# Decoder layer with a routed feed-forward: four shared groups ahead of the routed tiles, and an accumulating DMA in place of the gather of expert outputs

## The chip, the cores and the metric

The kernel is one program on one core of a Trainium2 chip. The core has five instruction streams that run side by side and meet at semaphores: TensorE (PE, matmuls, with its weight loads as PEld), VectorE (DVE), ScalarE (ACT), GpSimd (POOL) and SyncE (SP), which here issues DMAs only. The metric is the device time of one execution in microseconds, from the first to the last instruction on the core and what lies around it.

## The reference, cut to what matters

One decoder layer in float32 on 16 sequences of 128 tokens, 256 wide: a differential self-attention, a grouped cross-attention, then a mixture-of-experts feed-forward, each followed by a residual and a layer norm without weights.

```
x = layernorm(x + attn(x))
x = layernorm(x + xattn(x, ctx, ctx))
x = layernorm(x + ffn(x))
# ffn, T = 2048 tokens, E = 8 experts, top 2, hidden 640, 2 shared experts
scores = sigmoid(xt @ w_router.T)
topk_w, topk_i = top_k(scores, 2);  topk_w /= sum(topk_w)
out  = sum over the 2 chosen experts of topk_w * (silu(xt @ wg.T) * (xt @ wu.T)) @ wd.T
out += sum over the 2 shared experts of          (silu(xt @ sg.T) * (xt @ su.T)) @ sd.T
```

## The kernel before, in words

Every float32 matmul is made of three float16 products (high x high, high x low, low x high). The 2048 tokens are 16 blocks of 128, and `x_all` holds all of them in SBUF, a block in 256 columns.

**First block, attention.** A software pipeline runs over the 16 blocks. `pipeline` (L236 and the lines around it) writes out the iterations up to 4 and from 15 on, and runs 5 to 14 as a loop with a register as block number on each engine. SP prefetches input blocks, loads the shared experts' weight pieces, and fills the DRAM table `xs` (39 x 128 rows) with zeros once (L293). `load_x2` copies a finished block into a small buffer, from which `route_T` makes the router's logits.

**Second block, `experts`.** It has shared groups and routed tiles.

- A shared group is 4 blocks (512 tokens). Its 10 steps (2 experts x 5 slices of 128 hidden units) each do `group_up` on PE (12 matmuls by 512 tokens), tanh on ACT (L1236), two products on DVE (L1384, L1387), a float16 high part on ACT (L1241), the low part on DVE (L1392) and `group_down` on PE. After a group `add_group` (L1417) adds the sum in PSUM to `x_all`. It must wait until that group's tokens were scattered (`f_scat`), and PE's first `group_down` of the next group waits for it (`f_gy`).
- Besides, steps load and split the routed experts' 24 weight pieces (640 KB each, two staging halves in `wst`): `split_high` on ACT (L208) and `split_low` on DVE in two halves (L215). Eight pieces fall in each of groups 0, 1 and 2; in group 0 they stand in steps 2 to 9.
- Group 0 also carries the routing arithmetic on DVE, which ends with the slots `sl` of the 4096 (token, choice) pairs. POOL then scatters the rows of `x_all` into `xs` with 32 indirect DMAs (L1187), block after block, both choices of a block in turn.
- A routed tile is 128 rows of `xs`, all of one expert; there are 39. A tile has two halves of up products (`tile_up`), transposes of the hidden values (`h_T`), and 15 matmuls down (`down`). ACT copies the result out (`y_out`, L1270) and SP stores it in the DRAM table `ys` (L1159). SP loads tiles from `xs` two ahead (L1154).
- Groups 0, 1 and 2 come ahead of the tiles, group 3 (`flip=1`) behind them. During group 3 POOL gathers from `ys` the two expert rows of every token, 32 indirect DMAs (L1212) into a ring in `wst`. DVE weighs and adds them (`weigh`, L1399) and takes mean and variance (`spread`, L1408, L1409), POOL the reciprocal root by `power` (L1196 to L1205) for 4 blocks at a time, ACT normalises (`norm`, L1262) and SP stores 4 blocks at a time (L1172).

Of the kernel before, what the change touches and what calls it, by code (L numbers as in the profile page):

```python
# [43 lines left out]
ROWS = TILES * P  # L44

# [21 lines left out]
def build(nc, a, out):  # L67
    ctx = ExitStack()
    sems = ExitStack()
    with sems, ctx:  # L70
# [7 lines left out]
        x_all = sb("x_all", [P, B, E])  # L78
        wst = sb("wst", [P, 2, PW])
        wsh = sb("wsh", [P, NSH, 3, 2, PW], F16)  # L80
        xin = sb("xin", [P, G, E])
# [7 lines left out]
        zero = sb("zero", [P, E])  # L89
# [67 lines left out]
        A.x2 = sb("a_x2", [P, E])  # L157
        A.x2t_hi, A.x2t_lo = sb("a_x2t_hi", [P, EC, P], F16), sb("a_x2t_lo", [P, EC, P], F16)
        A.s_rdve = sem("a_rdve")
        A.s_x2in = sem("a_x2in")  # L160
# [33 lines left out]
        s_zero = sem("s_zero")  # L194
        s_wst = [sem("s_wst0"), sem("s_wst1")]
        s_xwhi, s_xwlo = sem("s_xwhi"), sem("s_xwlo")
        xs = nc.dram_tensor("xs", (ROWS, E), F32, kind="Internal").ap()
        ys = nc.dram_tensor("ys", (ROWS, E), F32, kind="Internal").ap()

# [20 lines left out]
        def pipeline(eng, body):  # L220
# [15 lines left out]
            with eng.Fori(5, B - 1) as b:  # L236
                body(b, 1, 1, 1, 1, 1, 2)
# [18 lines left out]
        def _(sp):  # L256
# [17 lines left out]
            def load_x2(r):  # L274


                sp.wait_ge(x2_ready, r + 1)
                sp.dma_start(A.x2[:], x_all[:, bass.ds(r, 1), :].rearrange("p o c -> p (o c)")
                             ).then_inc(A.s_x2in, 16)

            load_x(1)
            sp.dma_start(x_all[:], xv).then_inc(s_x, 16)
# [5 lines left out]
            for b in range(2, 6):  # L288
                load_x(b)
                if b == NSH * 3 // 2:  # L290

                    sp.wait_ge(s_pset, 11)
                    sp.dma_start(xs.rearrange("(n p) c -> p n c", p=P),  # L293
                                 zero[:].unsqueeze(1).to_broadcast([P, TILES, E])).then_inc(s_zero, 16)
# [4 lines left out]
            with sp.Fori(5, B - 1) as b:  # L299
                load_x(b + 1)  # L300
                load_x2(b - 4)
# [447 lines left out]
        def _(pe):  # L749
# [146 lines left out]
            def route_T(r):  # L896

                if type(r) is int:
                    pe.wait_ge(x2_ready, r + 1)
                    x2 = x_all[:, r, :]  # L900
                else:
                    pe.wait_ge(A.s_x2in, 16 * r)
                    x2 = A.x2[:]
# [114 lines left out]
        experts(nc, a, out, ctx, sems, ps, x_all, wst, wsh, lg, id16, id32, xin, xs, ys,  # L1018
# [3 lines left out]
def experts(nc, a, out, ctx, sems, ps, x_all, wst, wsh, lg, id16, id32, xin, xs, ys,  # L1022
# [13 lines left out]
    def sem(name):  # L1036
# [33 lines left out]
    RG = 2 * PW // (2 * E)  # L1070
    ring = wst[:].rearrange("p k n -> p (k n)")[:, 0:2 * RG * E].rearrange(
        "p (k g c) -> p k g c", k=2, g=RG)
    bn, mv = sb("e_bn", [P, B, 6]), sb("e_mv", [P, B, 2])
    ve, rs, mr, mh = sb("e_ve", [P, G]), sb("e_rs", [P, B]), sb("e_mr", [P, B]), sb("e_mh", [P, G])
# [13 lines left out]
    f_scat = sem("f_scat")  # L1088
    f_gin, f_gT, f_ghi, f_glo = sem("f_gin"), sem("f_gT"), sem("f_ghi"), sem("f_glo")
    f_xin = [sem("f_xin0"), sem("f_xin1")]  # L1090
# [7 lines left out]
    f_ys = [sem("f_ys0"), sem("f_ys1")]  # L1098

    c_mh, c_in, c_var, c_ve, c_rs, c_mr, c_nmr, c_n, c_out = (sem("w_" + n_) for n_ in (  # L1100
        "mh", "in", "var", "ve", "rs", "mr", "nmr", "n", "out"))
    c_ga = [[sem(f"w_g{k}{j}") for j in range(RG)] for k in range(TOPK)]
    N_CONST = 7
    HR = STEPS * (NG - 1)
    HL = HR + 2 * TILES
    h_of = lambda g: HL if isinstance(g, int) and g == NG - 1 else STEPS * g

    PPG = NE * 3 // (NG - 1)

    first_piece = lambda g: STEPS - PPG if isinstance(g, int) and g == 0 else 0  # L1110
# [6 lines left out]
    with nc.Block() as block:  # L1117
        @block.sync
        def _(sp):
# [4 lines left out]
            ysv = ys.rearrange("(n p) c -> n p c", p=P)  # L1124
# [6 lines left out]
            def load_group(g):  # L1131
                if not isinstance(g, int):

                    sp.wait_ge(f_gT, g)
# [610 lines left out]
```

## Time and profile before

| | us |
|---|---|
| device time, median of 3 runs | 1001.88 (996.11 to 1003.6) |
| device time of the profiled execution | 990.28 |
| its span, first to last instruction | 988.5 |
| mean granted TensorE clock | 0.884 of full |

| engine | busy us | share of the span | instructions |
|---|---|---|---|
| PE | 854.7 | 86% | 7471 |
| DVE | 662.9 | 67% | 1508 |
| ACT | 510.0 | 52% | 941 |
| POOL | 181.0 | 18% | 290 |

A row of the timeline gives start, duration, engine, source line, operation and operands, and in brackets how long the engine sat idle before it and who released it. The shares are averages over stages with different limits, so the table by stage below is the one to read first.

### The profile page before, as it was taken

The numbers are of one execution on the slowest core, as the hardware profiler recorded it, in microseconds if no ns is written. First come the engines' busy times: TensorE is split into PE (matmuls) and PEld (weight loads), VectorE is DVE, ScalarE is ACT, GpSimd is POOL, SyncE is SP. The second block draws the span as 40 slices with busy tenths as digits, with TensorE's granted clock in tenths as the row PEclk, the third lists the DMA queues.
The fourth block names the chain that finished last, engine by engine and source line by source line (L and its number), as shares of the span: only waits on it lengthen the run. The fifth ranks groups of instructions, "written<-read, shape, count | busy, mean of one in ns | idle before, by whom it ended". The sixth has DMA issues, their size and how long they took to land. (4 is left out here: it accounts for less than half of the span.)

```text
span 988.5 us, 20914 instructions
## 1 busy us (share of the span) xinstructions
PE 854.7 (86%) x7471; PEld 541.7 (55%) x7471; DVE 662.9 (67%) x1508; ACT 510.0 (52%) x941; POOL 181.0 (18%) x290
## 2 busy tenths in 40 slices
PE   3877799988899888999966788999899999999981
PEld 1444555545555555555543354556678878878640
DVE  2366776777777777667763299878666656656595
ACT  3434666565666555556544245545455555555333
POOL 3211121222111222012110004620000000000275
PEclk9666898888898877788876699999999999999997
DMA  7170000000000000000000226744011111111133
GB/s 223 59 266 6 7 7 12 5 5 11 11 11 11 2 8 11 11 5 1 1 1 1 83 80 205 231 151 142 23 44 54 44 45 54 44 49 45 44 113 116
DMA packets 37372, 55.44 MB, mean 56 GB/s; under 512 B 7744, under 2 KB 30784, under 8 KB 37312
## 3 DMA queue, kind: packets, MB, share of 16 engines
q1 hardware_dynamic: 34240, 46.21, 15.1%
q0 software_dynamic: 3072, 8.39, 2.6%
q8 instruction: 42, 0.69, 0.3%
q14 instruction: 18, 0.15, 0.1%
HBM read 35.19 MB, written 16.52 MB: 52 GB/s over the span
## 5 line engine op out<-in xcount | busy, mean ns | idle before, releaser
L1540 PE MATMUL ps<-wr,xr_hi 128*128 x624 | 129.3, 299 | 0.0
L578 DVE TENSOR_REDUCE c_qs<-ps 128x4 f16<-128x512 f32 x128 | 82.4, 691 | 50.2 <-PE ps L811 49.1
L578 DVE TENSOR_REDUCE a_qs<-ps 128x4 f16<-128x512 f32 x128 | 83.6, 689 | 44.2 <-PE ps L811 44.2
L1540 PE MATMUL ps<-xg_hi,wsh 128*128 128x512 f16 x320 | 103.1, 384 | 4.1 <-DVE xg_lo L1377 4.1
L1236 ACT ACTIVATE th<-ps 128x384 f32<-128x384 f32 (+1 forms) x118 | 57.2, 485 | 73.6 <-PE ps L1540 72.9
L448 ACT ACTIVATE a_pt<-ps 128x512 f32<-128x512 f32 x128 | 74.6, 601 | 36.5 <-PE ps L836 35.1
L1540 PE MATMUL ps<-wr,xr_lo 128*128 x312 | 93.4, 299 | 0.0
L448 ACT ACTIVATE c_pt<-ps 128x512 f32<-128x512 f32 x128 | 70.0, 601 | 44.5 <-PE ps L836 44.3
L1212 POOL DMA_INDIRECT wst<-ys,sl x32 | 31.8, 995 | 289.9 <-DMA ys<-y_sb 280.7
L1384 DVE SCALAR_TENSOR_TENSOR th<-th,ps 128x384 f32<-128x384 f32 (+1 forms) x118 | 64.7, 549 | 23.1 <-ACT th L1236 23.0
L1241 ACT ACTIVATE hs<-th 128x384 f16<-128x384 f32 x78 | 36.6, 470 | 79.8 <-DVE th L1387 79.8
L1540 PE MATMUL ps<-wr,ht 128*128 x585 | 70.2, 273 | 0.0
L1540 PEld LDWEIGHTS ps<-wr,xr_hi 128*128 128x128 f16 x624 | 59.5, 98 | 18.2
L1387 DVE SCALAR_TENSOR_TENSOR th<-th,ps 128x384 f32<-128x384 f32 (+1 forms) x118 | 65.4, 555 | 4.1
L1540 PE MATMUL ps<-wsh,ht_hi 128*128 128x256 f16 x320 | 54.8, 273 | 13.4 <-DVE ht_lo L1392 13.4
L811 PE MATMUL ps<-a_kt,a_qm 24*128 24x128 f16 x512 | 48.7, 235 | 20.3 <-DVE a_qs L578 20.2
L1540 PE MATMUL ps<-xg_lo,wsh 128*128 128x512 f16 x160 | 61.5, 384 | 0.0
L1540 PEld LDWEIGHTS ps<-wr,ht 128*128 128x128 f16 x585 | 57.2, 98 | 6.9
L830 PE MATMUL ps<-mask,id 128*128 128x512 f16 x128 | 57.7, 451 | 0.8 <-DVE a_qt L583 0.8
L1392 DVE TENSOR_TENSOR hs<-th,hs 128x384 f16<-128x384 f32 x78 | 38.4, 492 | 29.1 <-ACT hs L1241 29.1
L836 PE MATMUL ps<-a_qt,a_kt 32*128 32x128 f16 x512 | 56.3, 236 | 0.0
L325 POOL TENSOR_TENSOR a_rq<-a_rq,a_r 128x512 f32<-128x512 f32 x16 | 20.2, 1262 | 190.2 <-DVE a_rq L565 190.2
(218 smaller groups left out, 1798.5 us busy)
## 6 DMA issues: line engine op xcount, KB each, us to landing
wst<-in_wx SPq DMA_DIRECT2D x30, 640.0 KB, 4.2
xs<-zero SPq DMA_DIRECT2D x1, 4992.0 KB, 17.5
xin<-xs SPq DMA_DIRECT2D x39, 128.0 KB, 2.2
ys<-y_sb SPq DMA_DIRECT2D x39, 128.0 KB, 1.7
a_x<-in_x SPq DMA_DIRECT2D x16, 128.0 KB, 2.1
x_all<-in_x SPq DMA_DIRECT2D x1, 2048.0 KB, 10.3
out<-x_all SPq DMA_DIRECT2D x4, 512.0 KB, 3.3
xin<-x_all SPq DMA_DIRECT2D x3, 512.0 KB, 5.7
```

The costliest lines, as they stand in the source:

```text
L448: act.activation(t.pt[:, f, :, :].rearrange("p j n -> p (j n)"), t.sc[:, f % 2, :], ACT.Exp, scale=scale).then_inc(t.s_exped, 1)
L578: dve.tensor_reduce(qs[:, c:c + 4, f % 4, USED], t.sc[:, f % 2, :].rearrange("p (j n) -> p j n", j=4), AX.X, ALU.max, negate=True).then_in ...
L811: ins = pe.matmul(t.sc[:, f % 2, j * P:(j + 1) * P], t.qm[r, c, :], t.kt[r, c, :], start=True, stop=True)
L830: pe.matmul(t.sc[:, f % 2, :].rearrange("p (j n) -> p j n", j=NI), id16[:], mask4[:].unsqueeze(1).to_broadcast([P, NI, P]), start=True, st ...
L836: ins = pe.matmul(t.sc[:, f % 2, j * P:(j + 1) * P], t.kt[r, c, :], t.qt[r, c, :], start=not masked, stop=True, skip_group_check=masked)
L1212: pool.indirect_dma_start(ring[:, k, b % RG, :], None, ys, bass.IndirectOffsetOnAxis(ap=sl[k][:, b:b + 1], axis=0)).then_inc(c_ga[k][b % R ...
L1236: act.activation(th[:, k % 2, 0:n], gate[:, k % 2, 0:n], ACT.Tanh, scale=0.5 / WSCALE).then_inc(f_th, 1)
L1241: act.activation(dst, th[:, k % 2, 0:dst.shape[-1]], ACT.Copy).then_inc(f_hhi, 1)
L1384: dve.scalar_tensor_tensor(out=t, in0=t, scalar=1.0, in1=gate[:, k % 2, 0:n], op0=ALU.add, op1=ALU.mult).then_inc(f_act, 1)
L1387: dve.scalar_tensor_tensor(out=t, in0=t, scalar=0.5 / WSCALE ** 2, in1=up[:, k % 2, 0:n], op0=ALU.mult, op1=ALU.mult).then_inc(f_hid, 1)
L1392: dve.tensor_tensor(dst, th[:, k % 2, 0:dst.shape[-1]], hi, ALU.subtract).then_inc(f_hlo, 1)
L1540: ins = pe.matmul(o, l[x], r[y], start=(first and n == 0), stop=(last and n == m - 1), skip_group_check=not (first and last))
```

## The change

Four things are done at once.

1. All four shared groups run ahead of the tiles. The 24 weight pieces are spread over four groups, 6 in each (`PPG`), in group 0 in steps 4 to 9. The four groups are written out, without a loop.
2. A block of tokens in SBUF is now 258 columns (`x_row`): 256 values, the number of the token's row in a DRAM table `acc`, and a routing weight. The row numbers come from two new input tables (L288, L289 of the kernel after), loaded ahead of the zero fill. `xs` has rows of 258 too. Ahead of every 4 scatters POOL copies one choice's weights into the last column. The scatters go by group and choice, in the order (0,0), (1,0), (0,1), (2,0), (1,1), (3,0), (2,1), (3,1).
3. `acc` takes the place of `ys` and of the gather. `first_sum` stores x plus the shared experts' sum of a group in it. After each routed tile `y_out` scales the result by the weight that came with the row, and POOL adds the 128 rows to `acc` with an indirect DMA that accumulates. Each waits until the one before has landed. A tile buffer ring of 4 (`XR`) waits for the same semaphore.
4. Behind the last tile `acc` is read back in 8 loads of 2 blocks; mean, variance, root, normalisation and store follow, 2 blocks at a time. The attention pipeline's loop (blocks 5 to 14) is written out, and `load_x2` is gone.

```diff
+RW = E + 2
+XR = 4
+LOADS = 8
...
-            with eng.Fori(5, B - 1) as b:
+            for b in range(5, B - 1):
                 body(b, 1, 1, 1, 1, 1, 2)
...
+                    sp.dma_start(zero[:, E:E + 1], a["pad_row"]).then_inc(s_rowno, 16)
+                    sp.dma_start(x_row[:, :, E], a["acc_row"], allow_slow_non_contiguous=True).then_inc(s_rowno, 16)
+                    sp.wait_ge(s_rowno, 32)
...
-    PPG = NE * 3 // (NG - 1)
+    PPG = NE * 3 // NG
...
+            def first_sum(g):
+
+                sp.wait_ge(f_gy, 2 * g + 2)
+                sp.dma_start(rows[:, G * g:G * g + G, :], x_all[:, G * g:G * g + G, :]).then_inc(f_init, 16)
...
+            sp.wait_ge(f_acc, 16 * TILES)
+            for k in range(LOADS):
+                sp.dma_start(x_all[:, BL * k:BL * k + BL, :], rows[:, BL * k:BL * k + BL, :]).then_inc(c_ld[k], 16)
...
+            def scatter(g, k, nth):
+
+                bs = slice(G * g, G * g + G)
+                if k:
+                    pool.wait_ge(f_scat[g], 16 * G)
+                pool.tensor_copy(x_row[:, bs, E + 1], wgt[k][:, bs]).then_inc(f_wcol, 1)
+                pool.wait_ge(f_wcol, nth + 1)
+                for b in range(G * g, G * g + G):
                     pool.indirect_dma_start(xs, bass.IndirectOffsetOnAxis(ap=sl[k][:, b:b + 1], axis=0),
-                                            x_all[:, b, :], None).then_inc(f_scat, 16)
+                                            x_row[:, b, :], None).then_inc(f_scat[g], 16)
...
+            def add_tile(n):
+
+                pool.wait_ge(f_y, n + 1)
+                if n:
+                    pool.wait_ge(f_acc, 16 * n)
+                else:
+                    pool.wait_ge(f_init, 16 * NG)
+                row = xin[:, n % XR, E:E + 1].bitcast(U32)
+                pool.indirect_dma_start(acc, bass.IndirectOffsetOnAxis(ap=row, axis=0), y_sb[:, n % 2, :], None,
+                                        compute_op=ALU.add).then_inc(f_acc, 16)
...
             def add_group(g):
 
                 dve.wait_ge(f_gdown, g + 1)
-                dve.wait_ge(f_scat, 16 * TOPK * G * (g + 1))
+                dve.wait_ge(f_scat[g], 16 * TOPK * G)
...
+            for b in range(B):
                 spread(b)
```

The order of instructions is shown at two places, both on POOL. The first is the scatter into `xs`; `sl0` and `sl1` are the slots of the first and second choice, `f_scat` counts landings. Before, eight DMAs cover both choices of four blocks:

```order
L1187 DMA xs<-x_all,sl 4992x256 [waits f_slots]
L1187 DMA xs<-x_all,sl 4992x256 x7
L1187 DMA xs<-x_all,sl 4992x256 [waits f_scat]
L1187 DMA xs<-x_all,sl 4992x256 x7
L1187 DMA xs<-x_all,sl 4992x256 [waits f_scat]
```

In the kernel after, with the weights' copies between them:

```order
L1168 COPY x_row<-wgt 128x4 [waits f_slots,f_wgt]
L1171 DMA xs<-x_row,sl 4992x258 [waits f_wcol]
L1171 DMA xs<-x_row,sl 4992x258 x3
L1168 COPY x_row<-wgt 128x4
L1171 DMA xs<-x_row,sl 4992x258 [waits f_wcol]
L1171 DMA xs<-x_row,sl 4992x258 x3
L1168 COPY x_row<-wgt 128x4 [waits f_scat0]
L1171 DMA xs<-x_row,sl 4992x258 [waits f_wcol]
L1171 DMA xs<-x_row,sl 4992x258 x3
```

The second choice of group 0 now stands in places 9 to 12, behind the first choice of group 1; before, all of group 0 stood in places 1 to 8.

The second place is POOL's work behind the scatters. Before, 32 gathers stand among four rounds of `power`; the first rows of them and the last round are:

```order
L1212 DMA wst<-ys,sl 128x256 [waits f_ys1,f_ys0]
L1212 DMA wst<-ys,sl 128x256 x9
...
L1196 TENSOR_SCALAR e_ve<-e_mv 128x4 [waits w_var]
L1200 TENSOR_TENSOR e_rs<-e_ve,e_mh 128x4 [waits w_ve]
L1203 TENSOR_TENSOR e_mr<-e_mv,e_rs 128x4 [waits w_rs]
L1205 TENSOR_SCALAR e_mr<-e_mr 128x4 [waits w_mr]
```

After, the 39 adding DMAs and then eight rounds on two blocks each, of which the first is:

```order
L1185 DMA acc<-y_sb,xin 2176x256 [waits f_init,f_y]
L1185 DMA acc<-y_sb,xin 2176x256 [waits f_acc,f_y] x38
L1194 ISA
L1194 TENSOR_SCALAR e_ve<-e_mv 128x2 [waits w_var]
L1198 TENSOR_TENSOR e_rs<-e_ve,e_mh 128x2 [waits w_mh,w_ve]
L1201 TENSOR_TENSOR e_mr<-e_mv,e_rs 128x2 [waits w_rs]
L1203 TENSOR_SCALAR e_mr<-e_mr 128x2 [waits w_mr]
```

The gathers are gone from the end of the program, and all of `power` stands behind the last tile's add.

## Rows read from the trace of the kernel before

**Rows 1.** Windows by stage: stretch, length, busy us (instructions) of PE, PEld, DVE, ACT, POOL, clock, DMA share, GB/s
```profile
0.00:556.65 556.65, 464.10 (x4480) 265.43 (x4481) 366.27 (x909) 302.53 (x539) 107.87 (x209) 0.81 0.10 30
556.65:609.73 53.08, 44.75 (x249) 24.91 (x249) 42.61 (x86) 23.57 (x33) 8.21 (x10) 0.93 0.43 131
609.73:654.22 44.49, 41.00 (x251) 24.16 (x251) 35.95 (x53) 23.21 (x31) 25.47 (x25) 1.00 0.74 245
654.22:699.08 44.86, 41.23 (x252) 24.40 (x253) 35.59 (x53) 23.07 (x32) 0.00 (x0) 1.00 0.30 94
699.08:920.60 221.52, 220.05 (x1970) 177.36 (x1971) 136.23 (x310) 115.54 (x268) 0.00 (x0) 1.00 0.15 46
920.60:988.50 67.90, 43.57 (x274) 25.41 (x271) 46.24 (x101) 22.08 (x41) 39.46 (x48) 0.89 0.32 98
```

**Rows 2.** Windows again: attention iteration 4 (written out) and 5 (in the loop)
```profile
121.99:152.10 30.11, 27.12 (x281) 15.90 (x280) 22.19 (x56) 18.04 (x33) 6.25 (x12) 0.84 0.02 6
152.10:182.26 30.16, 27.45 (x281) 16.01 (x280) 21.94 (x56) 18.13 (x33) 6.28 (x12) 0.84 0.03 10
```

**Rows 3.** Timeline of PE across the end of a loop iteration
```profile
240.26 0.40 PE L767 MATMUL ps<-wo_hi,a_yt_hi 128*128 128x256 f16 x1
...
241.52 1.06 PE L788 MATMUL ps<-id,c_ks 128*128 128x128 f16 x8
```

**Rows 4.** Timeline of POOL: first and ninth scatter
```profile
599.68 1.23 POOL L1187 DMA_INDIRECT xs<-x_all,sl  x1 [42.74 <-DVE sl L1363]
...
614.43 0.96 POOL L1187 DMA_INDIRECT xs<-x_all,sl  x1 [4.07 <-DMA xs<-x_all,sl]
```

**Rows 5.** DMA issues in four windows: 599 to 604, 609 to 612, 931 to 936, 985 to 988
```profile
xs<-x_all,sl POOLq DMA_INDIRECT x3, 2.7
xs<-x_all,sl POOLq DMA_INDIRECT x2, 4.5
wst<-ys,sl POOLq DMA_INDIRECT x4, 2.7
out<-x_all SPq DMA_DIRECT2D x1, 512.0 KB, 2.9
```

**Rows 6.** DMA issues of the page: count, KB each, median us from issue to landing
```profile
xin<-xs SPq DMA_DIRECT2D x39, 128.0 KB, 2.2
x_all<-in_x SPq DMA_DIRECT2D x1, 2048.0 KB, 10.3
```

**Rows 7.** Timeline: DVE's first `add_group`, and PE behind it
```profile
615.95 1.28 DVE L1417 SCALAR_TENSOR_TENSOR x_all<-ps,x_all 128x512 f32 x2
...
617.29 0.60 PE L1565 MATMUL ps<-nought 128*128 128x512 f16 x2 [0.90 <-DVE x_all L1417]
```

**Rows 8.** Timeline: PE waits in groups 0 and 1; DVE ahead of the first tile
```profile
579.28 0.39 PE L1540 MATMUL ps<-wsh,ht_hi 128*128 128x256 f16 x2 [0.67 <-DVE ht_lo L1392]
...
638.74 0.39 PE L1540 MATMUL ps<-wsh,ht_hi 128*128 128x256 f16 x2 [1.16 <-DVE ht_lo L1392]
...
696.64 1.28 DVE L1377 TENSOR_TENSOR xg_lo<-ps,xg_hi 128x512 f16<-128x512 f32 x2
```

**Rows 9.** Timeline of the last tiles: PE's 15 matmuls down, DVE's last low part
```profile
919.48 1.80 PE L1540 MATMUL ps<-wr,ht 128*128 x15
...
922.26 0.43 DVE L1392 TENSOR_TENSOR hs<-th,hs 128x256 f16<-128x256 f32 x1 [0.48 <-ACT hs L1241]
```

**Rows 10.** Timeline of the tail, and POOL's power of one column in the attention
```profile
67.19 0.57 POOL L359 TENSOR_TENSOR a_rstd<-a_ve,mhalf 128x1 f32<-128x1 f32 x1
...
977.14 0.39 DVE L1408 BATCH_NORM_STATS2 e_bn<-x_all 128x6 f32<-128x256 f32 x1
...
980.97 0.23 POOL L1196 TENSOR_SCALAR e_ve<-e_mv 128x4 f32<-128x4 f32 x1 [1.94 <-DVE e_mv L1409]
981.28 1.04 POOL L1200 TENSOR_TENSOR e_rs<-e_ve,e_mh 128x4 f32<-128x4 f32 x1
982.96 2.07 ACT L1262 ACTIVATE x_all<-x_all,e_mr,e_rs 128x256 f32<-128x256 f32 x4 [1.82 <-POOL e_mr L1205]
```

More of the change, by code:

```diff
@@ L298, in _ @@
                         load_piece(sp, NE * 3 + k, k)
-            with sp.Fori(5, B - 1) as b:
+            for b in range(5, B - 1):
                 load_x(b + 1)
-                load_x2(b - 4)
             sp.wait_ge(s_zero, 16)
@@ L1217, in _ @@
-            power(NG - 2)
-            power(NG - 1)
+            for k in range(LOADS):
+                power(k)
         @block.scalar
@@ L1277, in _ @@
             group_high(0)
-            group(0)
-            with act.Fori(1, NG - 1) as g:
+            for g in range(NG):
                 group(g)
@@ L1297, in _ @@
             routed_tiles(act, unit)
-            group(NG - 1, flip=1)
-            norm(2)
-            norm(3)
+            y_out(TILES - 1)
+            for k in range(LOADS):
+                norm(k)
         @block.vector
@@ L1481, in _ @@
             group(0, extra=routing)
-            with dve.Fori(1, NG - 1) as g:
+            for g in range(1, NG):
                 group(g)
@@ L1500, in unit @@
                 else:
-                    add_group(NG - 2)
+                    add_group(NG - 1)
                 for half in range(2):
@@ L1512, in _ @@
             second_half_in(TILES - 1)
-            group(NG - 1, flip=1, extra=combine_rest, between=combine_first)
-            weigh(B - 4)
-            weigh(B - 3)
-            add_group(NG - 1)
-            dve.wait_ge(f_gy, 2 * NG)
-            spread(B - 4)
-            spread(B - 3)
-            for b in range(B - 2, B):
-                weigh(b)
+            for b in range(B):
                 spread(b)
@@ L1679, in _ @@
-            pe.wait_ge(f_glo, EC * NG)
-            x_T(0, 0, 16)
-            last_w = run_tiles(0, 0, tuple(range(TILES)), None, last=True)
-            group(NG - 1, flip=1)
+            pe.wait_ge(f_glo, EC * NG)
+            x_T(0)
+            w = weights_of(0)
+            for n in range(TILES):
+                if n == 0:
+                    group_down(HR - 1, STEPS - 1)
+                pe.wait_ge(f_xlo, n + 1)
+                tile_up(n, n, 0, w)
+                if n:
+                    h_T(n - 1, 1)
+                if n < TILES - 1:
+                    x_T(n + 1)
+                tile_up(n, n, 1, w)
+                w_next = weights_of(n + 1) if n < TILES - 1 else None
+                if n:
+                    down(n - 1, w_last)
+                else:
+                    pe.wait_ge(f_gy, 2 * NG)
+                h_T(n, 0)
+                w_last, w = w, w_next
```

319 lines of the change are left out of this document (112 added, 207 removed).

## The prediction

> **What bounds the kernel now.** I read the windows by stage first [rows 1]. They cut the span of 988.5 us into the attention (556.65), shared groups 0, 1 and 2 (53.08, 44.49 and 44.86), 39 routed tiles (221.52) and an end of 67.9 that holds group 3, the gather and the last normalisation. In the tiles PE is busy 220.05 of 221.52 us at full clock, so a tile takes 221.52 / 39 = 5.68 us of PE and nothing else matters there unless it is slower than that. In groups 1 and 2 PE is busy 41 of some 44.5 us. DVE, with 35 to 36 us, has room, so these are bound by PE with a few waits. Group 0 has 42.61 us of DVE work in 53.08 and PE waits for it. The end is another thing: PE needs 43.57 us of 67.9, POOL 39.46 us in 48 instructions, most of them gathers.
>
> Then come the windows of single attention iterations [rows 2] and PE's timeline across a back edge [rows 3], for the loop; POOL's timeline with the DMA tables [rows 4 to 6] for scatters and latencies; single waits in the groups [rows 7, 8]; and the last tile and the tail [rows 9, 10].
>
> **The attention: 0.** Iteration 4 is already written out and takes 30.11 us; iteration 5, the first in the loop, takes 30.16, with 56 DVE and 33 ACT instructions each [rows 2]. PE's six L767 matmuls and the next iteration's L788 follow each other at 240.26 and 241.52 [rows 3]: 1.26 us for six, 0.21 each, with the branch in between and no idle time printed. So ten written-out iterations give 10 x 0.05 = 0.5 us at most, and I take 0. Both rows have clock 0.84, which is a mix of the two levels, 2.4 and 1.2 GHz; nothing in the change touches it. `load_x2` and its wait go away, but `route_T` follows far behind. The row-number table is 2048 elements of 4 bytes, which SP waits for. No row shows such a transfer. Its bounds are 2.2 us, a small load [rows 6], and 10.3 us, the load with 2048 rows of 1 KB [rows 6]. The pieces queued behind it on SP are needed one iteration, some 30 us, later, and the zero fill later still; I take 0. Without that cover it would cost up to 10.
>
> **Group 0: -0.7.** It loses two of eight pieces, those of steps 2 and 3. PE waited there 0.67 us for DVE's low part [rows 8], which stood behind half a piece on DVE. Later steps carry routing and pieces as before, so what DVE saves beyond this is spent waiting. Bounds: 0 and 2 pieces x 2 halves x some 0.75 = 3.
>
> **Group 1: +3.9.** Here a wait gets longer. `add_group(0)` needs both choices of group 0 in `xs`. Before, these were scatters 1 to 8; POOL then waited 4.07 us, to 614.43, for them to land [rows 4], and DVE ran `add_group` at 615.95 [rows 7], with PE idle for 0.90 us behind it. Now the last one needed is the twelfth. Eight issues took from 599.68 to 614.43 - 4.07 = 610.36, so 1.34 us each [rows 4]. With three copies ahead, taken at 0.3 by POOL's small operation of 0.23 and its gap [rows 10], the twelfth starts at 599.68 + 0.9 + 11 x 1.34 = 615.3. It lands 2.7 us later on a quiet queue and 4.5 beside the piece loads [rows 5]. The DMA share is 0.74 in this stretch [rows 1], so 4.5: 619.8, that is 3.9 after 615.95. Bounds 2.1 and, with one more microsecond of load, 5. Queued behind that wait on DVE are a half piece and the next step's products, and PE's `group_down` stands behind `f_gy`, so the whole core stops; PE is the bound afterwards and makes nothing good. The second group's scatters are long done at its wait.
>
> **Group 3 goes ahead of the tiles: +43.3.** One more group at group 1's pace is 44.49 [rows 1] less its wait of 1.16 for a late piece [rows 8], 43.3. Bounds 42 (41 of PE and the waits halved) and 44.5.
>
> **The step from group to tiles: -1.0.** DVE split the inputs of group 3 (1.28 us at 696.64 [rows 8]) ahead of the last hidden low part. Now nothing follows, and the tile transposes find their input loaded. Bounds 0 and 2.
>
> All tiles thus come 43.3 + 3.9 - 1.0 - 0.7 = 45.5 us later.
>
> **The tiles: 0.** PE's work is the same. What is new is POOL's chain: an add is issued when the tile's result is out and the add before it has landed. If that takes over 5.68 us, it sets the pace. No row shows an accumulating DMA. It issues like a gather or a scatter (0.96 us [rows 4]), reads as the gather does and writes as the scatter does. The lower bound is the gather or the quiet scatter, 2.7 us; the upper one the two in a row, 5.4 [rows 5]. I take 3.6: issue and completion are paid once, so it is nearer to one transfer than to two. The window itself is quiet (DMA share 0.15 [rows 1]). At 3.6 there are 2 us to spare in each tile. Every edit here is covered by PE; if the cover were gone, each microsecond above 5.68 costs 39. The stores of `first_sum` (512 KB, 2.9 us [rows 5]) and the fourfold input ring lie ahead of their need.
>
> The Trainium skill (Collectives: The Full Stack, "The bandwidth ceiling") says that a reducing transfer reads two sources where a copy reads one, and so runs at half the copy's rate. By this the data part of the add would double. No run here shows it yet; it would leave the sum at 5.4 or under and so change nothing in the tiles.
>
> **The end, from the last tile's low part.** Before, it ended at 922.69 [rows 9] and the span at 988.5: 65.8 us. After, in series:
> - transposes 0.5, copy 0.4, 15 matmuls 1.8, `y_out` 0.4, gaps 0.1: 3.2 [rows 9];
> - the add, 3.6 and 0.1 to wake POOL: 3.7;
> - the first load of 256 KB: above 2.2 for 128 KB and below 2.9 for 512 KB, 2.5 [rows 5, 6], with SP's wake 2.6;
> - two blocks of `spread` on DVE at (977.14 to 977.67) 0.55: 1.1;
> - POOL's `power`, eight times. For four columns it ran from 980.97 to 982.92, 1.95. Its root took 1.04 for four and 0.57 for one [rows 10], so 0.71 for two; a round takes 1.95 - 0.33 + 0.05 = 1.67, eight 13.4. DVE needs 1.1 a round, the loads 10.3 / 8 = 1.3 [rows 6]: POOL is the slowest and both hide in it. Bounds 1.4 and 2.0 a round;
> - two normalisations, half of 2.07: 1.1; the store of 256 KB 2.5; the end 0.5.
>
> Together 28.2, and 28.2 - 65.8 = -37.6.
>
> **Sum.** 45.5 - 37.6 = +7.9 us, a span of 996.4 against 988.5. The profiled execution took 990.28, 1.8 around its span; it lies 11.6 below the median of the runs, 1001.88. I add the difference to the median: 1009.8, told as 1010. So the gather's 32 issues on POOL are saved, but they had group 3 beside them; now group 3 and the tail each stand alone.
>
> **The rivals.**
> - **The adds set the pace of the tiles.** For it: each waits for the one before. If the read, the add and the write of the eight rows that each of 16 engines holds are not pipelined, nothing in these rows bounds it. Against it: even the two transfers in a row make 5.4. It decides from 5.68 us on; at 6.5 us it costs 39 x 0.82 = 32, a time of 1042. Chance 0.14.
> - **Faster: written-out loops pay.** Registers and branches go from 10 attention iterations. To end over 1% below 1001.9, some 18 us must be found against my sum, 1.8 us an iteration. Against it stand 30.11 and 30.16 [rows 2] and the branch that PE's queue hides [rows 3]. At 1.9 us an iteration the time would be 1010 - 19 = 991. Chance 0.10, since the attention is 556 us and small differences add up there. The Trainium skill (Runtime: NRT & Kernel Launch, "Instruction fetch mechanics") states that a taken branch to code outside the fetched window stalls until it is fetched, and that kernels prefer unrolled code; this trace disagrees in that no engine stood still at the back edge. Of the price it gives no row here speaks.
> - **The longer wait in group 1 also costs clock.** PE would stand still for 0.90 + 3.9 = 4.8 us. In the attention, with waits of a microsecond, the granted clock is 0.81 [rows 1]; in group 1 it is 1.00. A fall to the lower level for some 8 us would halve PE there: +4, and with a late landing +1, 1015. Chance 0.10.
> - **The change doesn't shorten the end.** If `power` takes 1.95 us for two columns as for four, +2.3: 1012. This is inside the range.
>
> **How the numbers follow.** The forecast case has 0.66. Its own range, with the bounds above (group 1 -1.8 and +1.1, group 3 -1.3 and +1.2, add -0.9 and +1.8, power -2 and +2.6, group 0 -2.3 and +0.7) and some 4 us between medians, is 1000 to 1019. The whole range, 999 to 1024, leaves out most of the first rival and the faster one. A measurement of this kernel can tell about 1% from no change, here 10 us: 992 and 1012. Slower by over 1%: 0.13 of the first rival, 0.08 of the third, 0.21 of the forecast case, 0.42. Faster by over 1%: 0.08 and 0.03, 0.11. Within 1%: 0.47.
>
> **What would show each step right or wrong.** An attention stage within 5 us of 556. DVE's first add to `x_all` some 4 us later against the twelfth scatter, and PE idle for near 5 us there. Four groups of 44, 43 and 43 us behind the first. Tiles still at 5.68 us, with POOL idle between adds that take 3 to 5 us. Behind the last tile POOL busy in eight rounds near 1.7 us with ACT waiting for it, and 28 us from the last low part to the end. An add above 5.7 us, or an attention that is 10 us off, would make the prediction wrong.

## The result, and the profile after

| | before | after |
|---|---|---|
| device time, median | 997.0 us (10 runs) | 1013.22 us (10 runs, 1011.23 to 1015.76) |
| device time of the profiled execution | 990.28 | 1013.83 |
| its span | 988.5 | 1012.0 |

The ratio is 1.0155, with a 95% interval from 1.0133 to 1.0177: the changed kernel is slower by 1.3 to 1.8%. All ratios here compare only fast runs with fast runs, so they can differ from the quotient of the medians beside them. The forecast was 1010 us and the range 999 to 1024, so the time lies inside. But the forecast was built on a rise of 7.9 us over a median of 1001.88. With ten runs the median before came out at 997.0, and the rise is 16.2 us (1013.2 - 997.0), twice the forecast.

The windows of the kernel after, cut at the same events as [rows 1]: attention, groups 0, 1, 2 and 3, 39 tiles, end. The columns are those of [rows 1].

```profile
0.00:565.14 565.14, 470.98 (x4480) 268.27 (x4481) 367.69 (x909) 301.91 (x539) 107.16 (x209) 0.80 0.10 28
565.14:617.49 52.35, 43.75 (x248) 24.80 (x249) 39.97 (x82) 21.31 (x31) 8.36 (x11) 0.94 0.29 93
617.49:667.03 49.54, 42.49 (x250) 24.92 (x251) 33.00 (x49) 20.30 (x28) 28.53 (x32) 0.97 0.58 188
667.03:710.01 42.98, 40.64 (x251) 24.40 (x252) 31.50 (x47) 20.31 (x28) 0.00 (x0) 1.00 0.33 105
710.01:753.24 43.23, 40.16 (x244) 23.65 (x244) 31.23 (x46) 19.49 (x27) 0.00 (x0) 1.00 0.27 86
753.24:978.00 224.76, 221.44 (x1970) 176.64 (x1971) 136.26 (x311) 119.37 (x268) 57.69 (x37) 1.00 0.28 46
978.00:1012.00 34.00, 3.28 (x32) 2.38 (x29) 10.23 (x37) 10.77 (x21) 13.99 (x34) 0.64 0.43 131
```

Stage by stage against [rows 1], in us:

| stage | before | after | difference | forecast |
|---|---|---|---|---|
| attention | 556.65 | 565.14 | +8.5 | 0 |
| group 0 | 53.08 | 52.35 | -0.7 | -0.7 |
| group 1 | 44.49 | 49.54 | +5.05 | +3.9 |
| groups 2 (and 3), step to tiles | 44.86 | 42.98 + 43.23 | +41.35 | +42.3 |
| tiles | 221.52 | 224.76 | +3.2 | 0 |
| end | 67.90 | 34.00 | -33.9 | -37.6 |

The differences add up to 23.5 us. Without the attention they are 15.0 us, where the forecast had 7.9. So there are two questions: what the 8.5 us of the attention are, and which terms behind it were too small. Group 1, the tiles and the end hold the missing 7 us.

### The profile page after: what moved, and what is told of

Same layout as the page of the kernel before. It is cut to its first block and busy times, and to the rows that moved or that the text cites. A ratio compares the mean times of both kernels' runs of the same rounds, so it can differ in the third digit from the quotient of the medians.

```text
span 1012.0 us, 19465 instructions
## 1 busy us (share of the span) xinstructions
PE 862.7 (85%) x7471; PEld 545.1 (54%) x7471; DVE 649.9 (64%) x1476; ACT 513.5 (51%) x941; POOL 215.7 (21%) x321
## 5 line engine op out<-in xcount | busy, mean ns | idle before, releaser
L1185 POOL DMA_INDIRECT acc<-y_sb,xin x39 | 60.8, 1559 | 272.1 <-ACT y_sb L1253 269.1
```

What stands on the lines that cost most here:

```text
L1185: pool.indirect_dma_start(acc, bass.IndirectOffsetOnAxis(ap=row, axis=0), y_sb[:, n % 2, :], None, compute_op=ALU.add).then_inc(f_acc, 16)
```

## The attention: four runs

The first idea was that the written-out loop costs something. u1 makes that change alone, with `load_x2` gone as in the kernel after, in the kernel before; u2 undoes both in the kernel after.

```diff
-            with eng.Fori(5, B - 1) as b:
+            for b in range(5, B - 1):
                 body(b, 1, 1, 1, 1, 1, 2)
```

> The kernel before with one edit: the attention's loop over blocks 5 to 14 is written out, and load_x2 with its DMA is gone. It asks whether the 8.5 us that the attention gained in the trace of the kernel after come from this. Theory (the step of my prediction): written out or looped, an iteration is the same work in the same order, so 0 us: within 3 us of the kernel before, and the 8.5 us between the two profiles are the way in which low clock stretches fell in those two executions (one iteration of 34.5 us before, three of 33.4 after). Rival 1: the written-out loop costs about 0.8 us an iteration, 5 to 9 us in all, and the profile shows iterations of 33 us more often than every tenth. Rival 2: it is faster, by 3 us or more, since the copies and branches are gone.

> The kernel after with one edit undone: the attention's loop is a loop again, with load_x2. Theory (no effect of the loop): within 3 us of the kernel after, 1013, whose rows are 258 wide either way. Rival 1 (the written-out loop costs): 5 to 9 us less than the kernel after, 1005 to 1008, and an attention stage near 557 us in place of 565. Rival 2 (written out is faster): 3 us or more slower than the kernel after.

u1 took 994.36 us against 998.21 for the kernel before beside it, a ratio of 1.0005 (0.9914 to 1.0097). u2 took 1010.97 us, a ratio of 1.0171 (1.0076 to 1.0266) to the kernel before, where the kernel after has 1.0155. Neither way of writing the loop moves the time by more than the runs scatter. That scatter is large: the kernel before ran from 982.95 to 1002.61 us in this comparison, and the intervals leave room for some 9 us either way, as much as was looked for.

So I took a second trace of each kernel unchanged, b2 of before and a2 of after.

> The kernel before, unchanged, for a second trace of it. Theory (the attention's length belongs to the execution): from the first shared product to the end it takes 428.4 us again within 0.5, and the attention ahead of it is anything from 558 to 575, with as many more iterations of 33 to 35 us as it is longer. Rival (the kernel before has the shorter attention by itself): 558 to 560 again.

> The kernel after again, as the measure for x8 and l4 on the same chip, and for how its attention falls in another execution. If the 8.5 us between the two first attention stages (560.1 and 568.6 at the first shared product) belong to the executions and not to the kernels, this profile's stage is anywhere from 558 to 570; if to the kernel, 565 to 570 again.

The first product of group 0 on PE marks the end of the attention. It stands here for before, after, b2 and a2, each row from the timeline of its own trace:

```profile
560.10 0.58 PE L1540 MATMUL ps<-xg_hi,wsh 128*128 128x512 f16 x1 [1.50 <-DVE xg_lo L1377]
```
```profile
568.59 0.58 PE L1483 MATMUL ps<-xg_hi,wsh 128*128 128x512 f16 x1 [1.50 <-DVE xg_lo L1360]
```
```profile
576.72 0.58 PE L1540 MATMUL ps<-xg_hi,wsh 128*128 128x512 f16 x1 [1.50 <-DVE xg_lo L1377]
```
```profile
579.33 0.58 PE L1483 MATMUL ps<-xg_hi,wsh 128*128 128x512 f16 x1 [1.50 <-DVE xg_lo L1360]
```

The same kernel reached it at 560.10 in one execution and at 576.72 in another. The kernel after had 568.59 and 579.33; the last lies beyond both cases that the expectation of a2 gave (558 to 570, 565 to 570), and b2's beyond its 575. Windows of four iterations in a row of b2 show where a good part of the time goes:

```profile
214.60:249.40 34.80, 31.81 (x282) 17.64 (x281) 22.33 (x56) 18.21 (x33) 6.23 (x12) 0.70 0.02 8
249.40:279.70 30.30, 27.31 (x282) 15.92 (x281) 22.23 (x56) 18.11 (x33) 6.23 (x12) 0.84 0.03 9
279.70:310.10 30.40, 27.41 (x281) 15.95 (x280) 22.23 (x56) 18.11 (x33) 6.24 (x12) 0.84 0.03 9
310.10:344.90 34.80, 31.81 (x282) 17.64 (x280) 22.32 (x56) 18.21 (x33) 6.23 (x12) 0.70 0.02 8
```

DVE, ACT and POOL are busy for the same time in all four. PE needs 31.8 us instead of 27.3 where its mean granted clock is 0.70 instead of 0.84. Such an iteration costs 4.4 us, or some 3.3 where it takes 33.4. Of the ten iterations of blocks 5 to 14, one is over 33 us long in the trace of before (34.5), two in that of after, three in b2, and four in a2. Of the 16.6 us between before and b2, two more long iterations make 9; the rest lies in smaller differences in these ten and around them.

What lies behind that mark varies far less. In the table, "rest" is the span less the mark:

| kernel | span | first product of group 0 | rest |
|---|---|---|---|
| before, u1, b2 | 988.5, 986.4, 1006.8 | 560.1, 557.8, 576.7 | 428.4, 428.5, 430.1 |
| after, a2, u2 | 1012.0, 1022.5, 1011.6 | 568.6, 579.3, 565.1 | 443.4, 443.2, 446.6 |
| s1 | 1008.4 | 569.8 | 438.6 |
| p1 | 1007.3 | 569.6 | 437.8 |
| x8 | 1006.6 | 566.5 | 440.2 |
| l4 | 1002.3 | 562.1 | 440.2 |
| c1 | 1004.2 | 566.4 | 437.8 |
| m1, m1b | 985.9, 986.5 | 566.2, 566.5 | 419.7, 420.0 |

The rests of the first row lie within 1.7 us of each other, those of the kernel after and a2 within 0.2, and u2 is 3.2 above. b2 and u2 each ran 3.4 us at the lower clock at the step to the tiles, where the others of their row ran at the full one; that is 1.6 us, and most of the rest of u2's excess lies in group 0. What the change does is therefore the difference of the rests, 443.4 - 428.4 = 15.0 us in the first pair of traces, and 443.2 - 430.1 = 13.1 in b2 and a2. The medians agree where the prediction was measured: taking off the rest and the 1.8 us around the span, the attention has 997.0 - 430.2 = 566.8 us before and 1013.2 - 445.2 = 568.0 after. The profiled execution of before was simply one with a short attention. This is not so everywhere, though. Beside a2 the kernel before had a median of 1007.37 (29 runs) and the kernel after 1011.19, a ratio of 1.0055 (1.0032 to 1.0078). By the same subtraction the attention was 577.2 before and 566.0 after. The kernels' common first part thus differed by 1 us in one comparison and by 11 us the other way in the next. These subtractions take each rest from traces of other executions, so they are estimates.

The comparisons ran on different chips. The kernel before had medians of 998.2 (beside u1, u2, s1, p1) and 995.1 (beside c1, b2, d2) on two of them, and 1007.4 (beside a2, x8, l4, m1) and 1008.0 (beside m1b) on two others. On these last two only the kernel before has the loop. The same subtraction gives it 577 to 578 us of attention there, and 566 to 569 to the five kernels beside it (a2, x8, l4, m1, m1b), which have the ten iterations written out. u1 and u2, which vary the loop alone, ran on neither of them. So whether the loop costs some 10 us on such a chip was not tried. It did not show where u1 and u2 ran, and single executions of both forms are found at either end (looped 560.1 and 576.7, written out 557.8 and 579.3). Why an execution falls into many long iterations is open.

## The second choice comes late: s1

In group 1 of the kernel after, the timeline has POOL's twelfth scatter, DVE's first `add_group`, and PE behind it:

```profile
624.19 0.96 POOL L1171 DMA_INDIRECT xs<-x_row,sl  x1 [0.30 <-issue]
...
627.07 1.29 DVE L1388 SCALAR_TENSOR_TENSOR x_row<-ps,x_row 128x512 f32<-128x512 f32 x2 [3.36 <-DMA xs<-x_row,sl]
...
628.41 0.61 PE L1508 MATMUL ps<-nought 128*128 128x512 f16 x2 [4.27 <-DVE x_row L1388]
```

The twelfth scatter is issued 16.4 us after the first (at 607.80) and DVE goes on 2.9 us behind it. PE starts its matmuls 10.9 us into group 1, against 7.56 us before (617.29 - 609.73, [rows 1, 7]): 3.4 us later. Windows of group 1 show the other 1.7:

```profile
617.49:629.30 11.81, 7.54 (x43) 4.04 (x44) 7.52 (x12) 4.25 (x5) 9.26 (x11) 1.00 0.61 209
629.30:632.70 3.40, 3.40 (x15) 1.76 (x13) 3.19 (x5) 0.63 (x1) 2.92 (x3) 0.51 0.86 256
632.70:667.03 34.33, 31.55 (x197) 19.13 (x196) 22.29 (x33) 15.42 (x22) 16.36 (x18) 1.00 0.54 174
```

Right behind the wait of 4.27 us PE was granted 0.51, the lower level of 1.2 GHz, for 3.4 us. That costs half of them, 1.7 us. A wait of 4.1 to 4.4 us is followed by a stretch of 3.4 us at the lower clock in all seven traces that have the order of the kernel after (after, a2, u2, p1, x8, l4, d2), and before, u1 and b2, with a wait of 0.9 us, have none. s1 changes the order only.

```diff
-            for nth, (g, k) in enumerate(((0, 0), (1, 0), (0, 1), (2, 0), (1, 1), (3, 0), (2, 1), (3, 1))):
+            for nth, (g, k) in enumerate(((0, 0), (0, 1), (1, 0), (1, 1), (2, 0), (2, 1), (3, 0), (3, 1))):
```

> The kernel after with the scatters in the order group by group: (0,0), (0,1), (1,0) and so on, everything else as it is. add_group(0) then waits for the eighth scatter instead of the twelfth. POOL must wait once for the first four to land before it overwrites the weight column, some 3 to 4 us, so the eighth is issued near 13 us after the first instead of the twelfth at 16.4 us. Theory: PE's wait of 4.27 us ahead of the nought matmuls in group 1 falls to 1 to 2 us, the stretch of lower clock at 629 us behind it is gone, and group 1 takes 45 to 47 us instead of 49.5: 3 to 5 us off the whole. Rival: the stalls between choices make the last scatter so late that a later add_group waits, or the clock stretch stays; then 0 to 2 us off.

It took 1006.12 us, 1.0176 (1.0107 to 1.0245) times the kernel before beside it. Its group 1, in a window like the one of 49.54 us above:

```profile
618.66:664.15 45.49, 40.82 (x251) 24.32 (x252) 32.98 (x49) 20.31 (x28) 29.17 (x33) 1.00 0.63 201
```

It is 4.05 us shorter and at full clock throughout, though PE still waited 2.7 us. So, of the 4.05, 1.6 us come from the shorter wait and 1.7 from the clock; the last 0.8 are open. The kernel after itself needed 48.65 us for group 1 in a2, so the gain is 3.2 to 4.1 us. The rest fell by 4.8 us to 438.6 in this one trace. The runs don't resolve it: the ratio of u2, which has the old order, is 1.0171 beside s1's 1.0176.

## Adds and tiles: p1, x8, d2

The DMA tables of the window from 760 to 960 us, of the kernel after and then of p1, have queue, packets, MB and share of the DMA time, and for the adds the median us from issue to landing:

```profile
q0 software_dynamic: 4780, 4.36, 19.2%
...
acc<-y_sb,xin POOLq DMA_INDIRECT x34, 3.8
```
```profile
q0 software_dynamic: 1632, 4.46, 6.2%
...
acc<-y_sb,xin POOLq DMA_INDIRECT x34, 2.4
```

p1 takes away the adding, so that each token keeps one expert's rows:

```diff
-                pool.indirect_dma_start(acc, bass.IndirectOffsetOnAxis(ap=row, axis=0), y_sb[:, n % 2, :], None,
-                                        compute_op=ALU.add).then_inc(f_acc, 16)
+                pool.indirect_dma_start(acc, bass.IndirectOffsetOnAxis(ap=row, axis=0), y_sb[:, n % 2, :], None).then_inc(f_acc, 16)
```

> The kernel after with the adding DMA turned into a plain indirect write (the output is not the reference's: every token keeps the result of one expert only). It prices the adding by itself: in the kernel after an add takes 3.6 us from issue to landing, 1.56 us of issue on POOL, and 4.56 us from one issue to the next where they wait for each other. Theory: reading the destination costs a part of a transfer, so a plain write lands 0.7 to 1.3 us after issue earlier, near 2.7 us as the scatters do, with an issue of 0.96 us. Rival: the adding costs nothing and both take 3.6 us, since issue and completion set it. The tiles stay at 5.68 us either way.

The plain write landed after 2.4 us and occupied POOL for 0.96 us instead of 1.56. So adding costs 1.4 us of latency, 0.6 us of POOL, and three times the packets (4780 against 1632 for the same 4.4 MB) with three times the DMA time (19.2% against 6.2%). The Trainium skill (Collectives: The Full Stack, "The bandwidth ceiling") has a reducing transfer at half the rate of a copy. The trace agrees in direction; in DMA time it goes further, a factor of 3.1 (19.2% against 6.2%). One result of its single execution I had not expected: p1's tiles took 218.92 us from the first up product to the last, like those of the kernel before (218.86), while the kernel after had 221.94.

The missing 3 us show in the loads. A tile's load waits for the add four tiles earlier. The first two rows are the DMA tables of two short windows, around the issues at 896.00 and 913.32; the last are PE's transposes for the loads issued at 896.00 and 901.69:

```profile
xin<-xs SPq DMA_DIRECT2D x1, 129.0 KB, 2.1
```
```profile
xin<-xs SPq DMA_DIRECT2D x1, 129.0 KB, 3.4
```
```profile
898.93 0.39 PE L1542 MATMUL ps<-id,xin 128*128 128x128 f32 x2
...
904.73 0.44 PE L1542 MATMUL ps<-id,xin 128*128 128x128 f32 x2
```

A load issued at 896.00 lands at 898.1 and is used at 898.93: 0.8 us to spare. The next one, issued at 901.69, took 3.0 us, landed at 904.7, and PE used it at 904.73, at once. Four tiles of this trace took 6.37 to 6.39 us instead of 5.68, each behind a load of 3.0 to 3.4 us. PE's waits in the window from 760 to 960 name only a part of it, and put it down to the engine's own issue and not to the load:

```profile
PE ps L1483 <- issue: 1.7, 4, 0.5
```

x8 gives the loads a ring of eight, the new half in the weights' staging buffer, which is free by then:

```diff
-XR = 4
+XR = 8
...
+    def slot_of(n):
+        k = n % XR
+        if k < XR // 2:
+            return xin[:, k, :]
+        k -= XR // 2
+        return wst[:].rearrange("p k n -> p (k n)")[:, k * RW:(k + 1) * RW]
...
+                    if n == XR // 2:
+                        sp.wait_ge(s_xwlo, 3 * NX)
```

> The kernel after with one edit: a ring of 8 tile inputs in place of 4 (four of them in wst, which is free once all weight pieces are split). In the kernel after a tile's load is issued when the add four tiles earlier has landed, and lands 0.8 us before PE transposes it; where it took 3.0 to 3.4 us instead of 2.1, that tile took 6.38 us instead of 5.68. Theory (the adds' latency reaches PE through the ring): with 8 slots every load has tiles to spare, all tiles take 5.68 us, and 3 us come off: tiles 218.9 from first to last up product in place of 221.9. Rival: the slow tiles come from PE's register load of the expert number or its instruction stream, which slow down when adds share the DMA engines; then they stay at 6.1 to 6.4 in 4 to 6 tiles.

The window of its tiles, first up product to last, shows PE busy for all but 1.5 us, and the table of waits for the same 200 us is empty:

```profile
752.41:971.36 218.95, 217.48 (x1948) 174.97 (x1945) 135.27 (x307) 118.10 (x266) 57.69 (x37) 1.00 0.28 44
```

The slow tiles are gone though the adds are as before (3.8 us). The median was 1008.55 beside 1011.19 of a2, that is 2.6 us less. So the rival of a slow instruction stream falls, and the ring is shown as the path.

d2 issues every add twice, so that each routed result counts twice, and looks for the point at which the chain decides:

```diff
+                pool.wait_ge(f_acc, 32 * n + 16)
+                pool.indirect_dma_start(acc, bass.IndirectOffsetOnAxis(ap=row, axis=0), y_sb[:, n % 2, :], None,
+                                        compute_op=ALU.add).then_inc(f_acc, 16)
```

> The kernel after with every add issued twice, the second waiting until the first has landed (so every routed result counts twice in the output). It moves the serial chain past the bound: an add goes from 4.56 us to 2 x 4.56 = 9.1 us per tile. Theory (one chain of adds, each waiting for the one before, sets the pace of the tiles as soon as it is longer than PE's 5.68): tiles 9.1 us apart, 39 x 3.4 = 134 us more, 1145 in all, and PE idle at the tile inputs. Rival: a second add behind the first costs less since its descriptors and rows are warm, tiles at 7.5 to 8.5 us, 1085 to 1125.

```profile
751.39:1077.96 326.57, 257.13 (x1948) 189.53 (x1945) 140.86 (x307) 123.09 (x266) 113.64 (x73) 0.91 0.32 46
```
```profile
909.18 1.56 POOL L1185 DMA_INDIRECT acc<-y_sb,xin  x1 [2.83 <-DMA acc<-y_sb,xin]
913.22 1.56 POOL L1188 DMA_INDIRECT acc<-y_sb,xin  x1 [2.48 <-DMA acc<-y_sb,xin]
917.78 1.56 POOL L1185 DMA_INDIRECT acc<-y_sb,xin  x1 [3.01 <-DMA acc<-y_sb,xin]
```

Tiles came 326.57 / 38 = 8.59 us apart, and the time was 1126.03. The steps between issues are 4.04 and 4.56 us, together 8.6. The chain sets the pace as the theory said, but both figures of the expectation missed (9.1 us a tile, and 7.5 to 8.5 for the rival). Both adds of a pair take the same time from issue to landing, a median of 3.78 us for the first and 3.80 for the second, so the rival's reason (a cheaper second add) fails. What is 0.5 us shorter is POOL's step from the first landing to the second issue, 0.3 us, where 0.75 pass from the second landing to the next tile's add. The kernel after is 5.68 - 4.56 = 1.1 us a tile away from this.

## The end: l4

These are rows of POOL's timeline in the end of the kernel after: the last two adds and the first round of `power`, and the last store.

```profile
980.27 1.56 POOL L1185 DMA_INDIRECT acc<-y_sb,xin  x1 [4.12 <-ACT y_sb L1253]
984.83 1.56 POOL L1185 DMA_INDIRECT acc<-y_sb,xin  x1 [3.00 <-DMA acc<-y_sb,xin]
992.48 0.23 POOL L1194 TENSOR_SCALAR e_ve<-e_mv 128x2 f32<-128x2 f32 x1 [6.09 <-DVE e_mv L1380]
992.79 0.73 POOL L1198 TENSOR_TENSOR e_rs<-e_ve,e_mh 128x2 f32<-128x2 f32 x1
993.60 0.20 POOL L1201 TENSOR_TENSOR e_mr<-e_mv,e_rs 128x2 f32<-128x2 f32 x1
993.89 0.24 POOL L1203 TENSOR_SCALAR e_mr<-e_mr 128x2 f32<-128x2 f32 x1
994.21 0.22 POOL L1194 TENSOR_SCALAR e_ve<-e_mv 128x2 f32<-128x2 f32 x1
...
1005.67 0.23 POOL L1203 TENSOR_SCALAR e_mr<-e_mr 128x2 f32<-128x2 f32 x1
```
```profile
1007.05 0.37 SPq L1152 DMA_DIRECT2D out<-x_row  x1
```

The last tile's result was out at 983.59, but the add before it, issued at 980.27, had to land first: 1.2 us of waiting. Rounds are 1.7 us apart and eight take 13.4 us. The last store was issued at 1007.05 and landed 2.1 us later, at 1009.2. The span goes on to 1012.0. The trace's records of each engine's last instruction say why. POOL ends its program with a drain, which began at 1005.62 and took 6.16 us, while SP's took 0.01:

```
kernel   POOL's last operation ends   POOL's drain    SP's drain   span
before   982.93                       982.64 + 5.60   988.15       988.5
after    1005.90                      1005.62 + 6.16  1009.38      1012.0
l4       996.22                       995.93 + 6.17   1001.48      1002.3
m1       979.78                       979.49 + 6.17   985.01       985.9
```

In the kernel before, both ended together and the drain was out of sight. In the kernel after it adds 2.4 us: it ended at 1011.8, SP's at 1009.4.

l4 changes one constant:

```diff
-LOADS = 8
+LOADS = 4
```

> The kernel after with LOADS = 4: the tail works on 4 blocks at a time, as the kernel before did, four loads of 512 KB, four rounds of power. A round took 1.95 us on four columns before and 1.68 on two after. Theory (POOL's rounds are the tail's pace, and POOL's end-of-program drain, some 6 us from its last operation, ends the span): first round 2 to 3 us later, four rounds take 7.8 us instead of 13.4, so POOL ends 3 to 4 us earlier and the span with it, the tail 28 to 29 us instead of 31.9. Rival 1: the loads become the pace (the last lands 10 us after the first issue), 1 to 2 us off. Rival 2: the larger first load and last store eat it all: 0.

Its median was 1008.97 (1001.48 to 1020.63) beside 1011.19 of a2, a difference well inside that scatter. The rest was 440.2, against 443.4 and 443.2 for the kernel after; the tail, from the last tile's low part (973.35) to the end, took 28.98 us in place of 31.92. Four rounds are cheaper than eight, and the span again ended with POOL's drain.

## Together, and group 3 behind the tiles again: c1, m1, m1b

c1 has the ring, the fours, and the order of s1 for group 0 only.

> The kernel after with three repairs together: ring of 8, LOADS = 4, and scatter order (0,0), (0,1), (1,0), (2,0), (1,1), (3,0), (2,1), (3,1). All four groups stay ahead of the tiles, so against m1 only the place of group 3 (with 6 instead of 8 pieces to a group) differs. Theory (the repairs are separate terms and add up; the place of group 3 is the rest): from the first shared product to the end 443.2 to 443.4 us in the kernel after, less 3.1 (ring), 2.9 (tail in fours) and 4.0 (order) = 433.4, still 5 us longer than the 428.4 of the kernel before and 14 longer than the 419.7 of m1. Rival: the repairs overlap (the tail in fours gives less once the last add comes earlier, the order less since pieces are fewer) and it stays above 437.

It took 1005.07 us, 1.0132 (1.0082 to 1.0181) times the kernel before. The rest was 437.8 and not 433.4, so the rival's figure holds (above 437). Windows show group 0 and the last 3.5 us ahead of the tiles' first product:

```profile
562.98:616.53 53.55, 45.38 (x248) 25.21 (x249) 39.96 (x82) 21.17 (x31) 6.04 (x10) 0.91 0.29 93
616.53:663.57 47.04, 42.49 (x250) 24.84 (x251) 32.99 (x49) 20.37 (x29) 30.45 (x33) 0.96 0.62 196
...
749.00:752.46 3.46, 2.54 (x13) 1.79 (x14) 1.03 (x2) 0.41 (x2) 0.00 (x0) 0.64 0.00 0
```

The clock is 0.91 in group 0 (0.94 in the kernel after), 0.96 in group 1, and 0.64 in the short window. Group 0 took 1.2 us more than in the kernel after, group 1 1.5 more than in s1, and the step to the tiles 1.2 more. These make 3.9 of the missing 4.4 us. The rival's reason, repairs that overlap, is not what they show. a2, the kernel after unchanged, also took 53.57 us for group 0, and b2 also lost 1.6 us to the lower clock at the step to the tiles. In group 1 c1's wait (2.5 us) was no longer than s1's (2.7), but 3.4 us at the lower level followed in c1 and not in s1, nor in m1 and m1b with waits of 2.6 and 2.8 us. So the repairs add up except for the clock, which differs from execution to execution; a second trace of c1 was not taken.

m1 keeps the adding DMA, the ring, the fours and c1's order, and puts group 3 behind the tiles, where the kernel before had it. Its core:

```diff
-    PPG = NE * 3 // NG
+    PPG = NE * 3 // (NG - 1)
...
+            def early(s):
+                if s >= 4:
+                    spread(2 * s - 8)
+                    spread(2 * s - 7)
+
+            group(NG - 1, flip=1, extra=early)
+            dve.wait_ge(c_ld[NG - 1], 16)
+            add_group(NG - 1)
```

> A version that keeps the adding DMA of the kernel after but puts group 3 behind the tiles again, as before: 8 pieces in each of groups 0 to 2, scatter order (0,0), (0,1), (1,0), (2,0), (1,1), (3,0), (2,1), (3,1), ring of 8, tail in fours. acc gets x of group 3 without the shared sum; groups 0 to 2 are read back, and their mean and variance taken, during group 3, and the shared sum of group 3 is added in SBUF. Theory: what the kernel after lost is the cover of its tail by group 3. Here PE sets the end: 43 us of group 3 behind the last tile, then add_group 1.3, four blocks 2.3, power 1.95, norm 2.1 and store 2.9 or POOL's drain of 6: 54 to 56 us from the last tile's low part, against 65.8 before, so 8 to 12 us less than the kernel before, and 985 to 992 as median. Rival: DVE or the read-back of acc delays PE in group 3, as the weighing did before, and the gain is under 4 us.

> m1 once more, unchanged, since its ratio of 0.9845 was measured where the kernel before had a median of 1007.4 instead of 995 to 998. Theory (its gain is what lies behind the attention: 419.7 us in place of 428.4, and the attention is the same work): 8 to 10 us less than the kernel before, a ratio near 0.991, and 419.7 us within 1.5 from the first shared product to the end. Rival (its attention is also shorter by itself): 0.985 again. Other rival (its gain came from the long attention of the kernel before there): 0.995 to 1.00.

m1 took 989.24 us, 0.9845 (0.9808 to 0.9881) times the kernel before beside it; m1b 991.11, 0.9855 (0.9822 to 0.9888). Its last window, cut as the last of [rows 1] is:

```profile
928.20:985.90 57.70, 42.78 (x273) 25.75 (x271) 31.93 (x69) 22.16 (x41) 9.98 (x18) 0.94 0.26 78
```

PE is busy for 42.78 of 57.70 us, where the window of before took 67.90 with 43.57. DVE's work fell from 46.24 to 31.93 us: there is no weighing any more, and the mean and variance of groups 0 to 2 are hidden under group 3. From the last tile's low part (930.24) it is 55.65 us, inside the 54 to 56 expected, and the rest is 419.7, or 8.7 less than before. The medians are 18.1 and 16.9 us apart. The other 8 to 9 us are again attention, as the rival of m1b had it: the kernel before had medians of 1007.4 and 1008.0 in these two comparisons, so 577 to 578 us of attention by subtraction, and m1 568 to 569. Only the 8.7 us (10.4 against b2's rest) are shown to come from what m1 does. m1 was not run on a chip where the kernel before stood near 997; with its median of 989 to 991 it would be 6 to 8 us ahead there, an estimate from these medians.

c1 and m1 differ in the place of group 3 and the spread of the pieces. Their rests differ by 437.8 - 419.7 = 18.1 us, of which up to 3.9 are clock. That is the price of putting group 3 ahead: the tail, 29 us, stands alone.

## Why the prediction was right or wrong

- **Time and range.** 1013.2 lies in 999 to 1024 and 3 us above the forecast, but by luck: the rise was twice what I said, and the median before 4.9 us lower than the one I added to. The case of slower by over 1% came about (chance 0.42; within 1% had 0.47).
- **Attention 0.** Not refuted for the loop: u1 and u2 show no effect above their scatter of some 9 us, on the one chip where they ran. The statement that it would stay within 5 us of 556 failed, because I took one execution's attention for the kernel's (556.65 where the stage ends, 560.1 at the mark). At the mark it varied from 557.8 to 579.3 over the traces. The rule on instruction fetch that stood beside the rival (the Trainium skill, Runtime: NRT & Kernel Launch, "Instruction fetch mechanics") spoke for a price of the branch; u1 and u2 show none above that scatter.
- **Group 0, -0.7.** As forecast, -0.7.
- **Group 1, +3.9.** The mechanism was right, with the twelfth scatter 16.4 us behind the first (I had 15.6) and PE 3.4 us later. The term was mis-sized at 5.05, since the rival on the clock came true in part: 3.4 us at the lower level, where I had priced 8.
- **Group 3 and the step to the tiles, +42.3.** They took +41.35. Group 3 was 43.23, as forecast (43.3). Group 2, with six pieces instead of eight, gave 1.9 us that I had left out, and nothing shows the 1.0 of the step to the tiles.
- **The tiles, 0.** This step failed, at +3.2. I held the adds at 3.6 us against 5.68 and saw 2 us of cover. The add took 3.8 us, near enough, with 4.56 from issue to issue. But I looked only at the chain of adds and called the fourfold input ring ahead of its need. Its loads wait for the adds too, and had 0.8 us to spare, which a slow load used up. x8 shows it.
- **The end, -37.6.** It was -33.9: the tail took 31.9 us instead of 28.2 (whose terms as listed add up to 28.1). `power` was as forecast, 13.4 us. Missed were the last add, 4.9 instead of 3.7 since it waits for the one before it, and the end, 2.8 instead of 0.5, which is POOL's drain. Small ones make the rest.
- **The add's price.** 3.8 us lies between the bounds of 2.7 and 5.4, and beside the 3.6 taken. The rival of adds that set the pace fell; d2 shows that it begins where the chain passes PE's time.

## What to carry to other kernels

Work that hides a serial tail is worth its length: before a group of matmuls is moved ahead, price the tail that is left alone (here 32 us), and look for a way to keep the cheaper tail under it, as m1 does. When a resource is freed by a slower event than before (here an add's landing instead of a transpose), work out the slack of everything that waits for it, not only of the slow event's own chain. And compare kernels by stages of several traces: one kernel's first 560 us differed by 17 from one execution to another here, and its median by 10 from one chip to another.

## What the runs showed that I had not expected

- The drain at the end of POOL's program took 5.6 us (before) or 6.2 us (after, l4, m1), and ended the span where POOL worked to the end.
- An indirect add moves three times as many packets as an indirect write of the same rows, 4780 against 1632, and lands after 3.8 us against 2.4.
- In the attention the same DVE instruction took 0.22 us in one trace and 0.74 in another, with the same POOL instruction 0.04 us behind it. The first row pair is u1's, the second p1's:

```profile
149.43 0.22 DVE L628 TENSOR_SCALAR a_gsc<-gam,a_grs 128x2 f32<-128x2 f32 x1
149.47 0.70 POOL L344 TENSOR_TENSOR c_ks<-ctx_all,c_ks 128x256 f16<-128x256 f32 x1
```
```profile
149.19 0.74 DVE L626 TENSOR_SCALAR a_gsc<-gam,a_grs 128x2 f32<-128x2 f32 x1
149.23 0.67 POOL L342 TENSOR_TENSOR c_ks<-ctx_all,c_ks 128x256 f16<-128x256 f32 x1
```

In p1 DVE's instruction ends with POOL's (149.93 and 149.90), as if it had stood behind it. The Trainium skill (SBUF — State Buffer, "Who interferes with whom") has DVE and GpSimd share a pair of ports that one of them holds for a whole instruction. p1's rows agree with that; u1's, with the same order and the same 0.04 us between the starts, show no such delay, so what decides it is open. Whether such delays of 0.5 us turn ordinary iterations into long ones was not tried and is open.
